# Layer 1 attention scores: two heads on the 64-row halves of TensorE, maxima over bank pairs, causal zeros of the key-major scores by GpSimd, four part buffers

## The diff under test

- `q_pack` and `k_pack` hold both heads of a pair, one in partitions 0 to 63 and one in 64 to 127; each score matmul reads one half of the rows (64 instead of 128). Before, `q_pack` had a version for each head with zeros in the other half.
- The maxima of a pair of heads are reduced over both banks of a PSUM pair at once (four reductions for seven). From step 9 on they alternate between the pairs `pA` and `pC`.
- Six mask matmuls in place of eight on the query-major scores, none on the key-major ones: there the exponentials of the diagonal blocks that causality forbids are set to zero afterwards by GpSimd (`affine_select`, two for each pair), and the value matmuls wait for it.
- The exponentials are six (one for each head and phase), in the last ten pairs three over two banks each, in place of five.
- There are four part buffers, one for each batch, in place of two; a pack is 12 DMA issues in place of 18 with the same bytes; the memsets under the packs come in another order, with one region less.

```diff
--- before.py
+++ after.py
...
@@ -35,15 +35,18 @@
 
 QUANTS = (("weights", 0),) + tuple(("tokens", b) for b in range(BATCH)) + tuple(("hidden", u) for u in range(TILES // 2))
 WORK = 13824
-Q_PACK1, K_PACK = WORK + 8 * TOK // 2, WORK + 16 * TOK // 2
+K_PACK = WORK + 8 * TOK // 2
+PART_AT = K_PACK + 8 * TOK // 2 + TILES * 16 * 9
 TWO_BF16_ONES = float(np.array(0x3F803F80, np.uint32).view(np.float32))
 LAG = 10
 PAIRS1 = BATCH * 16 // 2
 PT_SLOTS = 4
+PT_WIDTH = 12 * P
 UNIT = 2 * I1
 UNITS = TILES // 2
 TAIL = PAIRS1 - LAG
 STEPS = PAIRS1 + LAG + 3
+ROOMY = UNITS + 1
 PT_AT = (0, 512, 1024, 896)
 Q_PARTS = (0, 0, 1, 1, 0, 2)
 K_PARTS = (0, 1, 0, 1, 2, 0)
...
@@ -178,8 +181,8 @@
         pf = spent_weights[:, 0:2048].rearrange("p (s n) -> p s n", s=2)
         xn2T = spent_weights[:, 2048:2560]
         sq_at = live_weights + 2 * HID + 7 * D
-        pparts = [arena[:, at:at + 3 * 512].bitcast(bf16).rearrange("p (n a t) -> p n a t", n=2, a=3)
-                  for at in (sq_at + 512, sq_at + 1024 + 2048 + 1536)]
+        pparts = [arena[:, PART_AT + i * 1536:PART_AT + (i + 1) * 1536].bitcast(bf16).rearrange("p (n a t) -> p n a t", n=2, a=3)
+                  for i in range(BATCH)]
         q_tok = prob_base[:, 1024:2048].rearrange("p (s n) -> p s n", s=2)
         c_tok = wrow[:, 0:512]
         xqT = xs_flat[:, 0:TOK].rearrange("p (b n) -> p b n", b=BATCH)
@@ -192,11 +195,11 @@
         cur[0] = 0
 
         cur[0] = 0
-        pT1 = take(PT_SLOTS * 2 * 1280).rearrange("p (s a n) -> p s a n", s=PT_SLOTS, a=2)
+        pT1 = take(PT_SLOTS * 2 * PT_WIDTH).rearrange("p (s a n) -> p s a n", s=PT_SLOTS, a=2)
         assert cur[0] <= WORK
 
         cur[0] = WORK
-        q_pack = take(2 * 8 * TOK // 2, bf16).rearrange("p (a r t) -> p a r t", a=2, r=8)
+        q_pack = take(8 * TOK // 2, bf16).rearrange("p (r t) -> p r t", r=8)
         k_pack = take(8 * TOK // 2, bf16).rearrange("p (r t) -> p r t", r=8)
         v_aug = take(TILES * H1 * (DH1 + 1)).rearrange("p (t h c) -> p t h c", t=TILES, h=H1)
         oaug = xs_flat[:, 0:512]
@@ -224,12 +227,11 @@
                 return wrow[:, :], c_w
             return (q_tok[:, b % 2, :], c_tok) if kind == "tokens" else (q_hid[b % 4], c_hid)
 
-        def prob_bank(e, u):
-
-            if e < TAIL:
-                return pB[:, u % 2, :]
-            n = (5 * (e - TAIL) + u) % 4
-            return (pB, pA)[n // 2][:, n % 2, :]
+        def max_pair(k, p):
+
+            return (pA, pC)[(3 * k + p) % 2] if k >= ROOMY else pA
+
+        PHASES = ((0, 512), (512, 1024), (1024, 1280))
 
         S = {}
 
...
@@ -302,16 +304,10 @@
 
                 sp.wait_ge(s("proj_l"), b + 1)
                 v = slice(b * SEQ, (b + 1) * SEQ)
-                for j, part in enumerate(K_PARTS):
-                    sp.wait_ge(s("packs_set"), 3)
-                    src = pparts[b % 2][:, 1, part, :]
-                    sp.dma_start(k_pack[j:P:8, :, v], src).then_inc(s(f"packed{b}"), 16)
-                for a in (1, 0):
-                    sp.wait_ge(s("packs_set"), 3 if a else 5)
-                    h = slice(64 * a, 64 * a + 64)
-                    for j, part in enumerate(Q_PARTS):
-                        src = pparts[b % 2][h, 0, part, :]
-                        sp.dma_start(q_pack[64 * a + j:64 * a + 64:8, a, :, v], src).then_inc(s(f"packed{b}"), 16)
+                for n, rows, ready in ((1, k_pack, 2), (0, q_pack, 4)):
+                    sp.wait_ge(s("packs_set"), ready)
+                    for j, part in enumerate(K_PARTS if n else Q_PARTS):
+                        sp.dma_start(rows[j:P:8, :, v], pparts[b][:, n, part, :]).then_inc(s(f"packed{b}"), 16)
 
             for b in range(BATCH):
                 pack(b)
...
@@ -398,17 +394,16 @@
 
                         pool.wait_ge(s("roped"), LAYERS * NT)
                         pool.wait_ge(s("scored"), LAYERS * NT)
-                        pool.memset(arena[:, Q_PACK1:K_PACK], 0.0).then_inc(s("packs_set"), 1)
                         pool.wait_ge(s("o_ps"), LAYERS * NT)
                         pool.wait_ge(s("oT_ps"), LAYERS * NT)
                         pool.memset(v_aug[:, :, :, DH1:DH1 + 1], 1.0).then_inc(s("vaug_zero"), 1)
                     half = 4 * TOK // 2
-                    if l == 1 and b in (1, 2):
-                        at = K_PACK + (b - 1) * half
+                    if l == 1 and b in (0, 1):
+                        at = K_PACK + b * half
                         pool.memset(arena[:, at:at + half], TWO_BF16_ONES).then_inc(s("packs_set"), 1)
-                    if l == 1 and b in (3, 4):
+                    if l == 1 and b in (2, 3):
                         pool.wait_ge(s("y_ps"), LAYERS * BATCH)
-                        at = WORK + (b - 3) * half
+                        at = WORK + (b - 2) * half
                         pool.memset(arena[:, at:at + half], 0.0).then_inc(s("packs_set"), 1)
 
             for u in range(UNITS):
@@ -419,6 +414,17 @@
                 pool.wait_ge(s("q_sub"), n + 1)
                 pool.tensor_tensor(blocks, blocks, qsc[:, n % 2, 0:UNIT // QB].unsqueeze(2).broadcast_to([P, UNIT // QB, QB]),
                                    ALU.mult).then_inc(s("q_out"), 1)
+
+            zero = pool.to_reg(0.0)
+            for e in range(PAIRS1):
+
+                slot = pT1[:, e % PT_SLOTS, :, :].rearrange("p a (k c) -> p (a k) c", c=P)
+                pool.wait_ge(s("e_done"), 6 * e + 4)
+                v = slot[:, 7:20:12, :]
+                pool.affine_select(v, v, [[0, 2], [1, P]], ALU.is_ge, zero, base=0, channel_multiplier=-1).then_inc(s("e_masked"), 1)
+                pool.wait_ge(s("e_done"), 6 * e + 6)
+                v = slot[:, 0:24:4, :]
+                pool.affine_select(v, v, [[0, 6], [1, P]], ALU.is_ge, zero, base=0, channel_multiplier=-1).then_inc(s("e_masked"), 1)
 
 
         @block.scalar
...
@@ -464,7 +470,6 @@
                 act.activation(xn2T, pC[:, 1, :], ACT.Copy).then_inc(s("xn2T_done"), 1)
                 if b >= 2:
                     act.wait_ge(s("proj_l"), b - 1)
-                    act.wait_ge(s(f"packed{b - 2}"), PACKED)
                 act.wait_ge(s("proj_ps"), 2 * b + 1)
                 act.activation(pf[:, b % 2, 0:512], pC[:, 1, :], ACT.Copy, scale=float(DH1) ** -0.5).then_inc(s("proj_done"), 1)
                 act.wait_ge(s("v1_ps"), b + 1)
...
@@ -608,12 +613,21 @@
                     act.wait_ge(s("onT_ps"), b + 1)
                     act.activation(on1T, pE[:, 1, :], ACT.Copy).then_inc(s("onT_done"), 1)
 
-            def prob_units(e):
+            def exponentials_causal(e):
 
                 slot = pT1[:, e % PT_SLOTS, :, :]
-                return ((slot[:, 0, 0:512], prob_bank(e, 0)), (slot[:, 1, 0:512], prob_bank(e, 1)),
-                        (slot[:, 0, 512:1024], prob_bank(e, 2)), (slot[:, 1, 512:1024], prob_bank(e, 3)),
-                        (slot[:, :, 1024:1280], prob_bank(e, 4).rearrange("p (a n) -> p a n", a=2)))
+                if e >= PT_SLOTS:
+                    act.wait_ge(s("pv_ps"), (e - PT_SLOTS) // 2 + 1)
+                for p, (lo, hi) in enumerate(PHASES):
+                    if e >= TAIL:
+                        act.wait_ge(s("e_ps"), 6 * e + 2 * p + 2)
+                        src = (pB, pA, pC)[p][:, :, 0:hi - lo]
+                        act.activation(slot[:, :, lo:hi], src, ACT.Exp).then_inc(s("e_done"), 2)
+                    for a in range(2) if e < TAIL else ():
+                        act.wait_ge(s("e_ps"), 6 * e + 2 * p + a + 1)
+                        act.activation(slot[:, a, lo:hi], pB[:, a, 0:hi - lo], ACT.Exp).then_inc(s("e_done"), 1)
+                    if p == 0:
+                        yield
 
             for k in range(STEPS):
                 e = k - LAG
@@ -633,19 +647,10 @@
                 if e == 2:
 
                     act.wait_ge(s("down_added"), UNITS)
-                if e in (1, 3):
-
-                    act.wait_ge(s(f"packed{2 + e // 2}"), PACKED)
-
-                for u, (dst, src) in enumerate(prob_units(e)) if probs else ():
-                    act.wait_ge(s("e_ps"), 5 * e + u + 1)
-                    if e >= PT_SLOTS and u == 0:
-                        act.wait_ge(s("pv_ps"), (e - PT_SLOTS) // 2 + 1)
-                    act.activation(dst, src, ACT.Exp).then_inc(s("e_done"), 1)
-                    if u == 1:
-                        if 3 <= k < UNITS + 3:
-                            hidden_copied(k, 1)
-                        drain_values(e)
+                for _ in exponentials_causal(e) if probs else ():
+                    if 3 <= k < UNITS + 3:
+                        hidden_copied(k, 1)
+                    drain_values(e)
                 if not probs:
                     drain_values(e)
                 if k % 8 == 0 and 1 <= k // 8 <= BATCH:
...
@@ -967,17 +972,13 @@
                 if k < PAIRS1:
 
                     b, r = divmod(k, 8)
-                    for i, (unit, heads, qt, src) in enumerate((
```

(137 more changed lines are left out.)

## What the kernel has to compute

```python
# layer 1, x: (4, 512, 128)
q = split_heads(jnp.einsum('bsd,kd->bsk', x, q_proj_weight))   # 16 heads of 8
k = split_heads(jnp.einsum('bsd,kd->bsk', x, k_proj_weight))
v = split_heads(jnp.einsum('bsd,kd->bsk', x, v_proj_weight))
scores = jnp.einsum('bhtc,bhkc->bhtk', q, k) * head_size ** (-0.5)
scores = jnp.where(causal, scores, -jnp.inf)
attn = jax.nn.softmax(scores, axis=-1)
out = jnp.einsum('bhtk,bhkc->bhtc', attn, v)
out = out.transpose(0, 2, 1, 3).reshape(B, S, d_k)
result = jnp.einsum('bsv,dv->bsd', out, o_proj_weight)
# x = x + result + fp4_ffn(x); the feed-forward runs beside the scores
```

## Where the time went without the edit

| | |
|---|---|
| time, median of 3 runs | 794.37 us (792.57 to 795.25) |
| profiled execution, own time | 791.27 us, span 789.4 us |
| busy, share of the span | PE 83%, DVE 71%, ACT 56%, GpSimd 36% |
| first scores on TensorE (L1354) | 536.8 us from the span's start |
| last maxima (L1354, last start) | 734.9 us |
| L1354, query-major scores, 256 matmuls | 68.5 us, mean 310 ns |
| L1356, mask matmuls on them, 256 | 48.6 us, mean 223 ns |
| L976, maxima, 224 reductions | 109.5 us, mean 530 ns |

### Its profile

How to read it: one execution, slowest core, us unless ns; L and a number is a source line. 1 busy time by engine, 2 the same in 40 slices (tenths; PEclk the granted TensorE clock), 3 DMA queues, 4 the chain that set the end, 5 groups by cost and what they waited for, 6 DMA issues and landing times.

```text
span 789.4 us, 12656 instructions
## 1 busy us (share of the span) xinstructions
PE 657.5 (83%) x4825; PEld 413.6 (52%) x4825; DVE 561.3 (71%) x984; ACT 444.2 (56%) x717; POOL 283.6 (36%) x161
## 2 busy tenths in 40 slices
PE   3559999997898689999987898456887798989896
PEld 2136676675444356766665454223565555556443
DVE  5798999995255579999973378547899576667201
ACT  3829999994211479999983134132222465556664
POOL 4445665660030456666640644310554100000000
PEclk9869999999899989999999899757898999999899
DMA  6400000000000000000000002053000000000000
GB/s 208 107 1 1 1 1 2 1 2 1 0 1 0 1 0 2 1 2 2 1 2 1 0 1 61 18 142 100 1 1 0 4 2 3 2 5 1 30 15 14
DMA packets 17191, 14.57 MB, mean 18 GB/s; under 512 B 6082, under 2 KB 15212, under 8 KB 17132
## 3 DMA queue, kind: packets, MB, share of 16 engines
q1 hardware_dynamic: 17132, 13.76, 6.1%
HBM read 6.22 MB, written 1.05 MB: 9 GB/s over the span
## 4 chain that ended last, share of the span: by engine, by line
PE 38%; DVE 11%; issue 5%; ACT 2%; SPq 2%; DMA 1%; POOL 1%; DVEq 0%; ACTq 0%; POOLq 0%
PE pE L1470 5%; DVE nm L976 4%; PE pA L1354 3%; PE pC L1263 3%; PE pB L1361 3%; SPq L324 2%; PE pB L1219 2%; PE pE L1302 2%; PE pC L1184 1%; PE pE L1188 1%; PE pB L1273 1%; PE pA L1287 1%; PE pE L1244 1%; PE pA L1288 1%; PE pA L1356 1%
## 5 line engine op out<-in xcount | busy, mean ns | idle before, releaser
L976 DVE TENSOR_REDUCE nm<-pA 128x1 f32<-128x512 f32 (+3 forms) x224 | 109.5, 530 | 40.3 <-PE pA L1356 39.9
L373 POOL TENSOR_TENSOR arena<-arena 128x512 f32<-128x512 f32 x64 | 85.4, 1357 | 117.5 <-ACT arena L560 64.0
L382 POOL TENSOR_TENSOR rn<-ss,mhalf 128x16 f32<-128x16 f32 x32 | 104.8, 3275 | 14.5 <-DVE ss L843 11.5
L644 ACT ACTIVATE arena<-pB 128x512 f32<-128x512 f32 x136 | 78.3, 602 | 45.3 <-PE pB L1363 42.2
L1354 PE MATMUL pA<-arena 128*128 128x512 bf16 (+3 forms) x256 | 68.5, 310 | 20.4 <-DVE nm L976 12.9
L1263 PEld LDWEIGHTS pC<-arena 128*128 128x128 f32 x512 | 61.5, 196 | 17.4 <-ACT arena L520 17.1
L1263 PE MATMUL pC<-arena 128*128 128x128 f32 x512 | 66.6, 284 | 2.7 <-ACT arena L520 2.6
L1361 PE MATMUL pB<-arena 128*128 128x512 bf16 (+3 forms) x217 | 56.1, 303 | 3.3 <-ACT arena L644 3.3
L1219 PE MATMUL pB<-identf,arena 128*128 128x128 f32 x256 | 37.6, 293 | 23.6 <-DVE arena L879 22.8
L516 ACT ACTIVATE arena<-pB 64x512 f32<-64x512 f32 x64 | 37.9, 592 | 31.0 <-PE pB L1219 30.4
L497 ACT ACTIVATE arena<-pC,b1e_sb 128x512 f32<-128x512 f32 (+1 forms) x24 | 16.4, 684 | 60.5 <-PE pC L1184 60.5
(11 more groups left out here) (225 smaller groups left out, 1532.0 us busy)
## 6 DMA issues: line engine op xcount, KB each, us to landing
arena<-arena SPq DMA_DIRECT2D x24, 128.0 KB
arena<-arena SPq DMA_DIRECT2D x48, 64.0 KB
arena<-wqkv SPq DMA_DIRECT2D x2, 768.0 KB, 5.0
x_tok<-x SPq DMA_DIRECT2D x4, 256.0 KB, 4.1
out<-lru_out SPq DMA_DIRECT2D x4, 256.0 KB, 2.3
arena<-w SPq DMA_DIRECT2D x2, 341.0 KB
rope_sb<-rope SPq DMA_DIRECT2D x1, 512.0 KB, 4.0
arena<-wo SPq DMA_DIRECT2D x2, 256.0 KB
```

The source lines that it names most:

```text
L373: pool.tensor_tensor(ropeA[:, v].rearrange("p (h d) -> p h d", h=HEADS), raw[:, g % 2, v].rearrange("p (h d) -> p h d", h=HEADS), table[:, ...
L382: pool.tensor_tensor(rn[:, g % 2, :], ss[:, g % 2, :], mhalf[:, :], ALU.pow).then_inc(s("rn_done"), 1)
L644: act.activation(dst, src, ACT.Exp).then_inc(s("e_done"), 1)
L976: dve.tensor_reduce(nm[:, b % 2, qt, 2 * r + heads.start:2 * r + heads.stop], src, AX.X, ALU.max, negate=True).then_inc(s("m_done"), 1)
```

## Measured

Slower: a run takes 0.74% more time than it did.

The changed kernel took 799.55 us (median of 7 runs, 794.21 to 803.22), the kernel before 793.72 us beside it: ratio 1.0074, 95% interval 1.0038 to 1.011. It is slower, where 757 us were forecast. The profiled execution took 797.41 us, its span is 795.7 us. The changed kernel was not run again beside the experiments, so an experiment is compared with it by the two ratios to the kernel before.

What follows compares the result with a forecast made beforehand. The prediction took TensorE, busy 97 of 105 us, to bound the steady scores, and a wait chain the projections. Savings of 11 + 3 + 20 + 3 = 37 us took 794 to 757 us, range 738 to 775.

Steps and rivals of the forecast that it cites:

- steady score steps: Score steps from 630 to 735 us: 4.3 to 4.4 us each instead of 5.3, about 20 us over 22 steps.
- TensorE sheds work, so the step gets shorter: Steady scores: without the eight key masks and with heads streaming together, TensorE work falls to 3 to 4 us a step.
- Two heads on 64-row halves may stream together: Steady scores: two heads on different 64-row halves may stream together, part of the estimated 3 to 4 us of TensorE work.
- The clock: Whole kernel: a lower granted clock for a less busy TensorE could take some gain back; no size given.
- Projections: Batch packs up to the first scores: four part buffers remove the wait and earlier zeros let packs land sooner, 11 us.
- Maxima beside the feed-forward: From 560 to 605 us: four reductions (3.3 us) replace seven (3.7 us), 0.4 us in each of eight steps, 3 us.
- Tail: Last steps: three wide exponentials for five save 0.3 to 0.4 us a step; the maxima's DMA chain stays; 3 us.
- The rival: Score steps: GpSimd's zeros over 7.5 us each, value products wait, about 805 us; slower in any way had chance 0.03.

## Looking back

### Why the prediction was wrong

The forecast was 757 us, the time 799.55 us, 0.74% above the kernel before (interval 0.38 to 1.1%).

**The main cause.** The steady score steps were forecast at 4.3 to 4.4 us, from TensorE's work of 3 to 4 us and ScalarE's of 3.5 us in a step. They take 5.1 us at full clock, as before (double steps of 10.2 and 10.1 us for 9.6 and 10.3), and with the lower clock 116.9 us over ten double steps for 105.2. The step that failed is "TensorE sheds work, so the step gets shorter". TensorE was full in the kernel before (9.58 of 9.60 us in one double step), but a second limit lay just as high, which the forecast put at nothing: TensorE refills two PSUM banks in one fixed order, each refill waits until ScalarE has read the bank, and each exponential until the refill is in. With the exponentials halved the changed kernel took 780.5 us, 19 us less; a double step took 8.6 us for 10.2, with TensorE busy for all of it. So TensorE's own work is 4.3 us in a step, above the 3 to 4 forecast, and up to 0.8 us in a step is waiting for ScalarE. The clock rose with it, from 0.87 to 0.95, so a part of the 19 us may be the clock's; at full clock the gain was 1.6, 0.4 and 0.5 us in three double steps, and in the last two TensorE waits 1.1 us for VectorE instead. Conversely, taking 8 mask matmuls (0.43 us) from every step of the kernel before, with GpSimd's zeros in their place, gave 793.8 us for 791.4: nothing gained, and the wait of TensorE's weight loads for VectorE went from 10.0 to 22.9 us. In the changed kernel it is the wait for ScalarE that grew, from 0.5 to 25 us at the weight loads and from 0.2 to 7.9 us at the matmuls behind them.

**TensorE's own saving was counted too high.** "Two heads on 64-row halves may stream together": they do, the pair of 512 columns is through in the time of one. But every turn between a half-row matmul and a 128-row mask costs 0.1 us (0.32 us to the next start for 0.22, and 0.16 for 0.05), six times in a step, so the first phase of the maxima takes 0.54 us, as before. With the masks on half rows too it takes 0.28 us, and the kernel 793.2 us at a ratio of 1.0018 for 1.0074 (intervals that touch). With full-row masks on the key-major scores as well, and so 16 more turns in a step, the kernel takes 838.1 us. In the key-major scores each head waits for its own bank, so the heads mostly don't stream together at all (the two of 256 columns start at 642.50 and 642.99 us). The Trainium skill, "TensorE: Matmul & The Clock Gate", Part 3, states that a weight load runs beside matmuls in flight only when their row groups differ. A 128-row weight load shares rows with every half-row matmul; by that rule it would have to wait. The trace agrees in that the weight loads of those masks waited 12 us in all, 52 times, in the steady stretch, where the kernel before has no such line. It disagrees in the kernel before: there a mask's 128-row load runs beside a 128-row matmul in flight (both start at 690.21 us), which by the same rule would have to wait too. So the rule as stated does not explain the turn, and its mechanism stays open.

**The clock was left out of the sum**, named only as something that "could take some back". The granted clock of 630 to 735 us fell from 1.00 to 0.87, a mean of the levels 2.4 and 1.2 GHz, and value products that took 2.27 us took up to 4.38 us. TensorE was busy 97 of these 105 us in the kernel before, and 91 in the changed one. With matmuls added where TensorE waits the clock rose to 0.97 and the ten double steps fell to 113.0 us, though the added matmuls themselves cost 0.4 us in each at full clock. That puts the clock's cost at an estimated 8 us of the 11.7. The executions of the changed kernel point the same way: 794.21 us at a mean clock of 0.928 over the whole span, 803.22 us at 0.909. So by this estimate it is mainly the clock that makes the kernel slower than before, and the round trip that keeps it from being faster.

**Projections, 11 us forecast, 7.8 us got** (first scores at 529.0 for 536.8 us). The wait did go, but not by the four buffers: with two buffers and the wait back the kernel took 798.2 us, ratio 1.0037, not slower, and the scores started at 530.0 us. That leaves the earlier zeros, which were not moved alone. The missing 3.3 us were lost by the same move: a memset of 3.5 us now lies on VectorE's statistics of a batch, a VectorE instruction of 0.17 us took 2.96 us (below), and the same work of VectorE that began at 490.36 us before begins at 493.62 us, 3.3 us later.

**Maxima beside the feed-forward, 3 us forecast, 1.5 us lost.** The price of the reductions was right (3.27 us in a pair, 3.3 forecast). But from 560 to 605 us VectorE is busy 41.1 of 45 us for 43.6, and the clock is 0.85 for 0.93. Both banks of the one PSUM pair are now read at a time, so TensorE cannot fill one while the other is read; yet its score matmuls waited no longer for VectorE than before (10.3 us for 10.2, from the first scores to the first DMA of the maxima). What grew is the wait of the feed-forward's matmuls for VectorE, 4.5 us for 2.3. No run separates this from the clock. A saving on the engine that is busy nearly all the time is only had if it stays so.

**Tail, 3 us forecast, 0.2 us lost.** Three wide exponentials for five save ScalarE's time (2.7 us a step for 3.0). Against it stand longer waits of TensorE from 735 us on, 7.7 us for 2.8 for ScalarE's copies of the value sums and 3.0 us for GpSimd's zeros, and the clock of that stretch, 0.89 for 0.94; their shares aren't separated.

**The rival** (GpSimd's zeros cost over 7.5 us in a step and slow the kernel) fell: they cost 0.41 + 0.87 = 1.3 us in a step, within the 1 to 2 us estimated, and the value products waited 3.0 us for them in all, all of it in the tail. The kernel was slower in another way than the one named. The 805 us put on this rival don't follow from its own numbers either: some 30 steps at 7.5 us for 5.3 are 66 us more, which with the other savings kept makes some 840 us (estimate).

What stays open: whether the kernel before also gets shorter with less work on ScalarE, why a turn between half and full rows costs time, how much of the gain with halved exponentials is the clock, and what the remaining 4 us or so of the ten double steps are, which the clock doesn't explain.

### What to carry to other kernels

Where two engines hand PSUM banks to and fro in a fixed order, count the round trip (refill, exponential, refill), not each engine's sum. That an engine is full does not say that no other limit lies as high: work taken from it can turn into waits one for one, and the test is to halve the other engine's work and look. Matmuls on row halves pay when they stand among their like; a full-row matmul between them gives it back. Price the clock as a term of the sum when TensorE is to become less busy, and look at what else runs where a memset is moved to.

### What the runs showed of the hardware

- Half-row and full-row matmuls in turn: 0.1 us more for each turn at full clock; two half-row matmuls of 512 columns on different halves take about the time of one.
- The granted clock was 0.75 in a double step in which TensorE was busy 12.35 of 13.80 us by the profile, a share of 89%; the busy share was no warning, since slow matmuls count as busy. Ahead of it TensorE was busy 9.03 of 10.20, 8.94 of 10.10 and 10.53 of 12.90 us, and the clock went 1.00, 1.00, 0.85. In the kernel before the like double steps had 9.58 of 9.60, 9.48 of 10.30 and 9.84 of 12.00 us, and the clock stayed at 1.00.
- A GpSimd memset can hold VectorE. In the changed kernel (timeline of GpSimd, then of VectorE) the first instruction below ends when the memset does, and those queued behind it end then or later; before, it took 0.17 us. Not every instruction is held: beside the next memset (490.56 us) two `tensor_tensor` of 64x512 took 1.76 us, as long as the same two at 467.78 us with no memset beside them.

```profile
474.54 3.51 POOL L407 MEMSET arena<- 128x4096 f32 x1 [6.27 <-PE pA L1139]
```

```profile
475.11 2.96 DVE L793 TENSOR_SCALAR vare<-mv 128x4 f32<-128x4 f32 x1
475.19 2.89 DVE L771 TENSOR_TENSOR arena<-arena,qsc 128x512 f32<-128x512 f32 x1
475.79 3.06 DVE L821 TENSOR_TENSOR xs<-pA,xs 64x512 f32<-64x512 f32 x2
```

The Trainium skill, "SBUF — State Buffer", section "Who interferes with whom", says that GpSimd and VectorE share a pair of SBUF ports, locked for a whole instruction by the one that starts first, when VectorE is in a two-port mode. The trace agrees with that for this one memset (475.11 + 2.96 = 478.07 us, the memset's end 478.05 us), but does not show the mode that VectorE was in; no run here moved the memset alone.
